# A two-layer transformer kernel: last batch in halves, residual loaded sooner, eight shared tiles ahead of the experts, first projections by groups of tiles

## Chip, cores and metric

The kernel is one program on one core of a Trainium2 chip. The time is the device time of one execution, in microseconds. The engines work from queues of their own: TensorE (PE, its weight loads are PEld), VectorE (DVE), ScalarE (ACT), GpSimd (POOL) and SyncE (SP), which only issues DMAs here. They wait for each other by semaphores.

## What is computed

Four residual steps on x of 4 batches, 512 rows and 256 columns, in fp32. Each is x = x + layernorm(f(layernorm(x))):

```python
x = x + ln(attn_with_memory(ln(x)))     # 16 heads, segments of 64
x = x + ln(moe(ln(x)))                  # the step of the first half of the change
x = x + ln(linear_attn(ln(x)))          # L1: the second half
x = x + ln(ln(x) @ (weight * scale_weight).T + bias)

# moe: 8 experts, top 1
logits = x @ router_w.T; top, id = top_k(logits, 1); gate = sigmoid(top)
routed = (silu(g) * u) @ w_down[id]     # g, u = split((x * gate) @ w_gate_up[id])
shared = (silu(g) * u) @ shared_down    # g, u = split(x @ shared_gate_up)
out = routed + shared

# L1 linear attention
q, k, v = x @ Wq.T, x @ Wk.T, x @ Wv.T
out = (q * cumsum(k * v, over the 512 rows) * 16 / 512) @ Wo.T
```

## The kernel before

The 2048 rows are 16 row tiles of 128 (NT = 16). A row tile holds four rows of each of the 32 segments, so every tile has rows of all four batches, and a column of the transposed x2 that belongs to batch 0 comes from every tile.

**Expert stage.** The routed rows are normalized, times their gate, and scattered to DRAM sorted by expert (`routed_rows`, L1043, on VectorE; 16 indirect DMAs of GpSimd, L635). They are read back as JOBS = 23 tiles of one expert each (L501). The shared expert runs over the 16 row tiles unsorted. All of it is one sequence of 39 tiles, numbered n: EARLY = 6 shared tiles, the 23 sorted ones, the last 10 shared ones (from LATE = 29). For a tile TensorE does gate_up (8 matmuls of 512 columns, L2015), the turn of the next tile's rows (L1935), down of the tile before (L2034) and the turn of this tile's hidden rows (L2026). ScalarE does silu (L1510) and the copies out of PSUM; VectorE does `hidden` (silu times up, L976) and `norm_row` (the normalized rows of a shared tile, L970). In `last_body` of VectorE (L1048) the order is written out by hand: hidden(2), place_rows, the 16 routed rows; norm_row(4) stands behind it (L1112).

**From the experts to x2.** When the last expert's outputs are stored, GpSimd gathers them by pairs of row tiles (L650). VectorE's `x2_work` (L1170) has three steps in one call, each for another pair: `norm_x2` of the pair two before, `make_x2` of the one before, `moe_sum` of this one. It is called behind hidden of every late tile from the third on (X2_FROM = 2), and the rest behind the last tile. TensorE turns the normalized pairs (`turn_x2`, L2172), X2_LAG = 5 tiles behind, ScalarE copies them to x2T.

**L1, per batch b.** `project(b, e)` makes k, v and q for half e of the columns, 512 rows wide (L2201); ScalarE copies k (L1627); `running_sums` on VectorE multiplies, sums along the rows and multiplies by q (L1194 to L1200); `project_o` (L2222) in two halves of two tiles; ScalarE sums its squares (L1632); VectorE scales them (L1209), GpSimd takes the power -0.5 (L629); `make_x3` adds the residual x2n (L1221) and takes statistics; `ln_apply` gives xn3 (L959); `turn_x3` (L2242), a copy (L1657), `ffn` (L2231), `take_ffn` (L1233), squares, scale, power, `make_x4` (L1245), and one store of the batch by SP (L517). SP loads the residual of batch b + 2 behind the store of batch b (L519). While one batch is in its norms, TensorE projects the next; for the last batch (b = 3) there is no next. All of TensorE's projections of batch 0 stand behind the last `turn_x2` and its copy.

Of the kernel before, what the change touches and what calls it, by code (L numbers as in the profile page):

```python
# [5 lines left out]
P = 128  # L6
# [3 lines left out]
NJ = S // P  # L10
# [7 lines left out]
EARLY = 3 * NT // 8  # L18
# [90 lines left out]
def sandwich(nc, dram, out):  # L109
    with ExitStack() as ctx:  # L110
# [272 lines left out]
        X2_FROM = 2  # L383
        X2_LAG = X2_FROM + 3

# [37 lines left out]
        def _(sp):  # L423
# [96 lines left out]
            for par in range(2):  # L520
                sp.wait_ge(x4_stored[par], 16 * (B // 2))
# [3 lines left out]
        def _(pool):  # L525
# [135 lines left out]
            for k in range(4 * NT, 4 * LNS, 4):  # L661
                rstds(k)


        @block.vector
        def _(dve):
# [376 lines left out]
            def routed_rows():  # L1043
                for t in range(NT):
# [67 lines left out]
            norm_row(4, 4, 0)  # L1112
# [23 lines left out]
            for n in range(3, EARLY):  # L1136
# [51 lines left out]
            def running_sums(b, e):  # L1188
# [4 lines left out]
                qb, kb, vbk = (work[0:3] if e == 0 else [work[3], flat[0], flat[1]])  # L1193
# [12 lines left out]
            def scales(ready, count, k, b, kind):  # L1206

                dve.wait_ge(ready, count)
                dve.tensor_scalar(lnv[:, k:k + NJ], sumsq[:, kind, b], 1.0 / D, EPS, ALU.mult, ALU.add).then_inc(ln_var, 1)  # L1209
                done[1] += 1  # L1210
                done[2] += NJ
                return k, done[1]

            def make_x3(b, stats):
# [5 lines left out]
                for x in range(NJ):  # L1220
                    dve.scalar_tensor_tensor(out=x3[:, m, x], in0=pair(mflat[x // 2])[:, x % 2], scalar=lnr[:, k + x:k + x + 1],  # L1221
                                             in1=x2n[:, m, x], op0=ALU.mult, op1=ALU.add).then_inc(o_used, 1)
                dve.wait_ge(o_used, NJ * (b + 1))
                return ln_stats(x3[:, m])

            def take_ffn(b):

                m = b % 2
                for jj in range(2):
                    dve.wait_ge(f_done, 2 * b + jj + 1)  # L1230
                    if b == 0:
                        dve.wait_ge(centred, 2)
                    dve.tensor_tensor(fout[:, m, 2 * jj:2 * jj + 2], pair(ffn_banks[jj]),  # L1233
                                      bias.unsqueeze(1).to_broadcast([P, 2, D]), ALU.add).then_inc(f_used, 1)

            def make_x4(b, stats):
# [7 lines left out]
                for x in range(NJ):  # L1244
                    ins = dve.scalar_tensor_tensor(out=x4[:, m, x], in0=fout[:, m, x], scalar=lnr[:, k + x:k + x + 1],  # L1245
                                                   in1=x3[:, m, x], op0=ALU.mult, op1=ALU.add)
                ins.then_inc(x4_ready, 1)

# [3 lines left out]
            for b in range(B + 1):  # L1252
                if b < B:
                    of_o = scales(o_squared, 2 * b + 2, done[2], b, 0)
                if b and b != B - 1:

                    take_ffn(b - 1)
                if b < B:
                    of_x3 = make_x3(b, of_o)
                if b == B - 1:  # L1260
                    take_ffn(b - 1)
                if b + 1 < B:
                    running_sums(b + 1, 0)
                if b:
                    of_f = scales(f_squared, 2 * b, done[2], b - 1, 1)
                if b < B:
                    ln_apply(xn3[:, b % 2], x3[:, b % 2], of_x3, xn3_ready)
                if b + 1 < B:
                    running_sums(b + 1, 1)
                if b:  # L1270
                    make_x4(b - 1, of_f)


        @block.scalar
        def _(act):
# [349 lines left out]
            def keys(b, e):  # L1625
                act.wait_ge(qkv_done[e], 3 * b + 1)
                act.copy(kbuf[:, e], (work[1] if e == 0 else flat[0])[:, 0:S]).then_inc(k_copied[e], 1)  # L1627
# [13 lines left out]
            def f_squares(b):  # L1641
                for jj in range(2):
                    act.wait_ge(f_used, 2 * b + jj + 1)
                    sum_squares(1, b, jj, fout[:, b % 2, 2 * jj:2 * jj + 2], f_squared)
# [3 lines left out]
            for b in range(B):  # L1648
                o_squares(b)
                if b:  # L1650
                    f_squares(b - 1)
                if b + 1 < B:
                    keys(b + 1, 0)
                    keys(b + 1, 1)
                for jj in range(2):
                    act.wait_ge(t3_done, 2 * b + jj + 1)
                    act.copy(x3T[:, b % 2, 2 * jj:2 * jj + 2].rearrange("p j d -> p (j d)"),  # L1657
                             mflat[jj][:, 0:2 * D]).then_inc(x3T_copied, 1)
            f_squares(B - 1)
# [3 lines left out]
        def _(pe):  # L1663
# [526 lines left out]
            for p in range(NT - EARLY - X2_LAG + 1, NT // 2):  # L2190
                turn_x2(p)

            def project(b, e):

                banks = [work[0], work[1], work[2]] if e == 0 else [work[3], flat[0], flat[1]]
                if b:

                    pe.wait_ge(vh_done[e], b)
# [6 lines left out]
            pe.wait_ge(x2T_copied, NT // 2)  # L2205
# [78 lines left out]
```

## Time and profile before

| | |
|---|---|
| median of 3 runs | 1190.91 us (1190.06 to 1192.79) |
| profiled execution | 1190.61 us, its span 1188.9 us |
| TensorE busy, granted clock | 1131.0 us (95%), 0.984 |
| VectorE, ScalarE, GpSimd busy | 745.3, 612.5, 236.5 us |
| attention layer | to about 835 us |
| expert stage | about 835 to 1092 us |
| L1 | 1092 to 1189 us |

The chain of work is followed back from the last instruction; its shares say which engine the span hangs on. A row of the timeline has the start, the busy time, the engine, the line of the kernel and the operation; in brackets the idle time ahead of it and who ended it. "x8" means that eight instructions are merged in the row. A tile of 512 columns in fp32 is two matmul instructions.

### The profile page before, as it was taken

Reading aid. Unit: us, or ns where it says so; the run is one execution under the profiler, and the core shown is the slowest. Engines: PE = TensorE matmul, PEld = TensorE weight load, DVE = VectorE, ACT = ScalarE, POOL = GpSimd, SP = SyncE. Lnnn points to the kernel's source line nnn. Section 1 sums busy time; section 2 is a strip of 40 time slices with the busy share of each in tenths; the row PEclk is TensorE's granted clock in tenths of the full one; section 3 lists DMA queues with packets and bytes.
Section 4 is the critical chain, followed back from the end, with each engine's and each line's share of the span. In section 5 each row is a group of like instructions: output and inputs, shape, how many; then the busy total and the mean of one; then the engine's idle time right before and its main releaser. Section 6 shows DMA issues by size and latency. Waiting matters only on the chain.

```text
span 1188.9 us, 21672 instructions
## 1 busy us (share of the span) xinstructions
PE 1131.0 (95%) x7828; PEld 831.1 (70%) x7828; DVE 745.3 (63%) x2053; ACT 612.5 (52%) x1496; POOL 236.5 (20%) x271
## 2 busy tenths in 40 slices
PE   5989999999999999999999999999879999997995
PEld 3667887878878788787887878878556666664554
DVE  4776677877778777787777877785512111286574
ACT  5556657566575665756656566566323333332222
POOL 4212111121121211212112121110140100252111
PEclk9989999999999999999999999999989999998998
DMA  9000000000000000000000000032921111022012
GB/s 313 15 1 15 15 1 19 1 19 18 2 19 1 19 19 2 19 2 19 18 2 18 2 19 6 1 108 76 364 78 41 45 49 41 31 76 85 1 35 71
DMA packets 44232, 50.17 MB, mean 42 GB/s; under 512 B 3449, under 2 KB 39937, under 8 KB 44001
## 3 DMA queue, kind: packets, MB, share of 16 engines
q1 hardware_dynamic: 41488, 41.57, 10.7%
q0 software_dynamic: 2640, 7.21, 1.8%
q8 instruction: 66, 1.08, 0.4%
q14 instruction: 38, 0.30, 0.1%
HBM read 36.45 MB, written 12.32 MB: 41 GB/s over the span
## 4 chain that ended last, share of the span: by engine, by line
PE 89%; DVE 6%; issue 2%; POOL 1%; DMA 1%; ACT 1%; POOLq 0%; DVEq 0%; SPq 0%; ACTq 0%
PE work L1709 19%; PE work L2015 10%; PE work L1803 10%; PE work L1727 10%; PE readp L1818 9%; PE memp L1840 6%; PE memp L2034 5%; PE work L1753 3%; PE work L1779 3%; PE work L1739 3%; PE work L1791 2%; PE work L2201 1%; PE memp L2026 1%; PE work L1763 1%; POOL rows_by_expert L635 1%
## 5 line engine op out<-in xcount | busy, mean ns | idle before, releaser
L559 POOL TENSOR_TENSOR arena<-arena,ones_s 128x512 f32<-128x512 f32 x128 | 135.4, 1063 | 620.8 <-ACT arena L1317 428.3
L1709 PE MATMUL work<-arena,wqkv 128*128 128x512 f32 x512 | 240.9, 603 | 0.7 <-ACT arena L1290 0.7
L1338 ACT ACTIVATE arena<-readp,rden 64x128 f32<-64x128 f32 x448 | 162.3, 362 | 68.7 <-DVE rden L728 62.6
L1709 PEld LDWEIGHTS work<-arena,wqkv 128*128 128x128 f32 x512 | 90.0, 191 | 81.5 <-issue 76.6
L2015 PE MATMUL work<-arena 128*128 (+1 forms) x312 | 140.5, 592 | 0.6 <-issue 0.6
L734 DVE SCALAR_TENSOR_TENSOR delta<-readp,rden,arena 64x128 f32<-64x128 f32 x384 | 134.4, 350 | 9.6
L1317 ACT COPY arena<-work 128x512 f32<-128x512 f32 x128 | 74.8, 584 | 123.6 <-PE work L1709 123.2
L801 DVE SCALAR_TENSOR_TENSOR arena<-arena 128x512 f32<-128x512 f32 (+1 forms) x192 | 91.0, 509 | 62.3 <-POOL arena L559 38.4
L1818 PEld LDWEIGHTS readp<-mem,arena 128*128 128x128 f32 x896 | 112.7, 192 | 24.3 <-issue 23.2
L1727 PE MATMUL work<-wqkv,arena 128*128 128x128 f32 x1024 | 127.8, 278 | 0.0
L976 DVE TENSOR_TENSOR arena<-arena,work 128x512 f32<-128x512 f32 x39 | 26.8, 688 | 159.3 <-ACT arena L1510 159.3
L1818 PE MATMUL readp<-mem,arena 128*128 128x129 f32 x896 | 120.6, 277 | 1.4 <-issue 1.4
L1727 PEld LDWEIGHTS work<-wqkv,arena 128*128 128x128 f32 x1024 | 119.3, 192 | 3.3 <-issue 0.5
L1803 PE MATMUL work<-arena 128*128 128x256 f32 x512 | 117.9, 388 | 0.0
L1803 PEld LDWEIGHTS work<-arena 128*128 128x128 f32 x512 | 114.7, 306 | 0.3 <-ACT arena L1378 0.3
L2015 PEld LDWEIGHTS work<-arena 128*128 128x128 f32 x312 | 55.9, 189 | 57.1 <-issue 57.1
L1349 ACT COPY mem<-memp 128x258 f32<-128x258 f32 x224 | 72.9, 378 | 22.2 <-PE memp L1840 17.2
L1510 ACT ACTIVATE arena<-work 128x512 f32<-128x512 f32 x39 | 23.3, 597 | 110.8 <-PE work L2015 110.8
L2034 PE MATMUL memp<-arena 128*128 (+1 forms) x312 | 76.8, 389 | 0.2 <-ACT arena L1514 0.2
L1324 ACT ACTIVATE arena<-work 128x512 f32<-128x512 f32 x128 | 75.8, 605 | 0.0
L1840 PE MATMUL memp<-delta,arena 64*128 64x129 f32 x768 | 69.3, 299 | 5.8 <-DVE delta L734 5.8
L1840 PEld LDWEIGHTS memp<-delta,arena 64*128 64x128 f32 x768 | 50.9, 188 | 30.3 <-issue 28.8
(188 smaller groups left out, 1534.5 us busy)
## 6 DMA issues: line engine op xcount, KB each, us to landing
arena<-in_L_ffn_w_gate_up_dram SPq DMA_DIRECT2D x8, 1024.0 KB, 14.1
arena<-in_L_ffn_w_down_dram SPq DMA_DIRECT2D x8, 512.0 KB, 12.3
arena<-rows_by_expert SPq DMA_DIRECT2D x23, 128.0 KB, 2.0
outputs_by_expert<-arena POOLq DMA_DIRECT2D x23, 128.0 KB, 2.0
arena<-in_L_attn_x_dram SPq DMA_DIRECT2D x4, 512.0 KB, 5.7
wqkv<-in_L_attn_Wq_dram SPq DMA_DIRECT2D x16, 128.0 KB, 2.5
wqkv<-in_L_attn_Wk_dram SPq DMA_DIRECT2D x16, 128.0 KB, 2.4
wqkv<-in_L_attn_Wv_dram SPq DMA_DIRECT2D x16, 128.0 KB, 2.4
```

The lines of the kernel that those rows point to most:

```text
L559: pool.tensor_tensor(plus1[:, qk], raw[:, qk, g], ones_s[:].to_broadcast([P, S]), ALU.add).then_inc(plus1_done[c], 1)
L734: ins = dve.scalar_tensor_tensor(out=delta[o, p, 0:DK], in0=readp[r][k, p, 0:DK], scalar=rden[k, i % 2, b:b + 1], in1=vb[n.par][o, g, jj + ...
L801: ins = dve.scalar_tensor_tensor(out=a, in0=a, scalar=1.0, in1=x, op0=ALU.min, op1=ALU.max)
L1324: act.activation(sigma_places(1 - n.par, g, qk), like(work[k][:], qk), ACT.Exp).then_inc(freed[k], 1)
L1338: ins = act.activation(fromm[own(r + p), g % 2, jj + r], readp[r][o, p, 0:DK], ACT.Copy, scale=rden[o, i % 2, b:b + 1])
L1709: ins = pe.matmul(w[:], wqkv[:, m, qk, x], xT[:, x, g], start=(x == 0), stop=(x == DC - 1))
L1727: ins = pe.matmul(w[:, j * P:(j + 1) * P], xT[:, c, g, j * P:(j + 1) * P], wqkv[:, m, 2, c], start=(c == 0), stop=(c == DC - 1))
L1803: ins = pe.matmul(w[:, 0:D], tokens[:, c], wo[:, c], start=(c == 0), stop=(c == H - 1))
L1818: ins = pe.matmul(readp[r][:, p, 0:MEM], sqk[n.par][:, g, 2 * (jj + p) + r], mem[:, 2 * r + p, 0:MEM], start=True, stop=True)
L1840: ins = pe.matmul(memp[r][:, p, 0:MEM], skt[n.par][own(r), g, jj + p], rhs, start=(i == 0 and p == 0), stop=False, skip_group_check=True)
L2015: ins = pe.matmul(work[2 * par + half][:], xj[:, par, c * P:(c + 1) * P], up_part(wshared)[:, c, half * F:(half + 1) * F] if e is SHARED e ...
L2034: ins = pe.matmul(mflat[1][:, 0:D], hcol[:, par, k * P:(k + 1) * P], down_part(wshared)[:, k] if e is SHARED else wexp_flat[:, ds(e * EXPE ...
```

## The change

- EARLY is 8 instead of 6: eight shared tiles stand ahead of the sorted ones and eight behind.
- On VectorE place_rows comes before hidden(2), norm_row(4) before the routed rows, and the routed rows are done in two parts of eight with hidden(3) and norm_row(5) between them.
- X2_FROM is 1 instead of 2 (so X2_LAG is 4): x2_work begins in the second late tile.
- Batch 0's projections are split by columns: those of the first 12 row tiles (for one of the six, 14) are issued ahead of and between the last two turns of x2, the rest behind the last. Two of the six results lie in other PSUM banks.
- SP loads the residual of batch b + 2 as soon as x3 of batch b is made, ahead of the store of batch b.
- The last batch goes through scale, power, x3, norm, turn, ffn, squares, x4 and store in halves of two tiles. On VectorE batch 2's ffn results are taken between batch 3's norms, and batch 2's x4 stands ahead of batch 3's ffn result.

```diff
-EARLY = 3 * NT // 8
+EARLY = NT // 2
-        X2_FROM = 2
+        X2_FROM = 1
+        first_banks = [[work[0], work[3]], [work[1], mflat[0]], [work[2], flat[(NT // 2 + X2_LAG + LATE) % 2]]]
...
-            for b in range(B):
+            for b in range(B - 1):
+                if b + 2 < B:
+                    sp.wait_ge(o_used, NJ * (b + 1))
+                    sp.dma_start(x2n[:, b % 2], x2_v[b + 2]).then_inc(x2n_loaded[b % 2], 16)
                 sp.wait_ge(x4_ready, b + 1)
                 sp.dma_start(out_v[b], x4[:, b % 2]).then_inc(x4_stored[b % 2], 16)
-                if b + 2 < B:
-                    sp.dma_start(x2n[:, b % 2], x2_v[b + 2]).then_inc(x2n_loaded[b % 2], 16)
+            for jj in range(2):
+                sp.wait_ge(x4_ready, B + jj)
+                sp.dma_start(out_v[B - 1][:, 2 * jj:2 * jj + 2], x4[:, last, 2 * jj:2 * jj + 2]).then_inc(x4_stored[last], 16)
...
+                place_rows()
                 hidden(2, 0)
-                place_rows()
-                routed_rows()
+                norm_row(4, 4, 0)
+                routed_rows(0, NT // 2)
+                hidden(3, 1)
+                norm_row(5, 5, 1)
+                routed_rows(NT // 2, NT)
...
+            b = B - 1
+            of_o0 = scales(o_squared, 2 * b + 1, b, 0, 0, 2)
+            of_o1 = scales(o_squared, 2 * b + 2, b, 0, 2, 2)
+            of_x30 = make_x3(b, of_o0, 0, 2)
+            of_x31 = make_x3(b, of_o1, 2, 2)
+            normed(b, of_x30, 0, 2)
+            take_ffn(b - 1, 0)
+            normed(b, of_x31, 2, 2)
+            take_ffn(b - 1, 1)
+            of_f = scales(f_squared, 2 * b, b - 1, 1)
+            make_x4(b - 1, of_f)
+            take_ffn(b, 0)
+            of_f0 = scales(f_squared, 2 * b + 1, b, 1, 0, 2)
+            take_ffn(b, 1)
+            make_x4(b, of_f0, 0, 2)
+            of_f1 = scales(f_squared, 2 * b + 2, b, 1, 2, 2)
+            make_x4(b, of_f1, 2, 2)
...
+            o_squares(B - 1)
+            for jj in range(2):
+                turned_x3(B - 1, jj)
+                f_squares(B - 2, jj)
+            for jj in range(2):
+                f_squares(B - 1, jj)
...
+            x2T_groups = x2T[:, :, 0:S].rearrange("p c (g x) -> p c g x", g=NSEG)
+            def project_first(w, e, t0, t1, count=False):
+                bank = first_banks[w][e][:, 0:S].rearrange("p (g x) -> p g x", g=NSEG)[:, :, 4 * t0:4 * t1]
+                for c in range(DC):
+                    ins = pe.matmul(bank, wqkvT[:, w, c, e * P:(e + 1) * P], x2T_groups[:, c, :, 4 * t0:4 * t1],
+                                    start=(c == 0), stop=(c == DC - 1))
+                if count:
+                    ins.then_inc(qkv_done[e], 1)
+            there = NT - 4
...
+            pe.wait_ge(x2T_copied, there // 2)
+            project_first(1, 0, 0, there)
+            project_first(2, 0, 0, there)
+            project_first(0, 0, 0, there)
+            turn_x2(NT // 2 - 2)
+            project_first(1, 1, 0, there)
+            project_first(0, 1, 0, there)
+            pe.wait_ge(x2T_copied, NT // 2 - 1)
+            project_first(2, 1, 0, NT - 2)
+            turn_x2(NT // 2 - 1)
+            pe.wait_ge(x2T_copied, NT // 2)
+            for w in (1, 2, 0):
+                project_first(w, 0, there, NT, True)
+            project_first(1, 1, there, NT, True)
+            project_first(2, 1, NT - 2, NT, True)
+            project_first(0, 1, there, NT, True)
...
-            pe.wait_ge(x2T_copied, NT // 2)
-            project(0, 0)
-            project(0, 1)
...
+            project_o(B - 1)
+            ffn(B - 2, 0)
+            ffn(B - 2, 1)
+            for jj in range(2):
+                turn_x3(B - 1, jj)
+                ffn(B - 1, jj)
```

## Rows read from the trace of the kernel before

**Rows 1.** The page's part 4: the chain that ended last, by engine.
```profile
PE 89%; DVE 6%; issue 2%; POOL 1%; DMA 1%; ACT 1%; POOLq 0%; DVEq 0%; SPq 0%; ACTq 0%
```
**Rows 2.** The timeline of 852 to 886.5 us, from routing to the first expert.
```profile
852.67 0.69 DVE L976 TENSOR_TENSOR arena<-arena,work 128x512 f32<-128x512 f32 x1 [1.76 <-ACT arena L1510]
...
855.99 5.38 DVE L1045 TENSOR_SCALAR arena<-Y,lnm,arena 128x256 f32<-128x256 f32 x16
...
857.28 1.21 POOL L635 DMA_INDIRECT rows_by_expert<-arena  x1 [17.92 <-DVE arena L1045]
...
861.74 0.69 PE L1935 MATMUL readp<-ident,arena 128*128 128x128 f32 x2 [3.98 <-DVE arena L970]
...
876.99 0.96 POOL L635 DMA_INDIRECT rows_by_expert<-arena  x1 [0.30 <-issue]
...
881.60 0.69 PE L1935 MATMUL readp<-ident,arena 128*128 128x128 f32 x2 [6.61 <-DMA arena<-rows_by_expert]
...
885.73 1.02 PE L2015 MATMUL work<-arena 128*128 x2
```
**Rows 3.** The timeline of VectorE from 1070 us: last pairs of x2, first running sum.
```profile
1074.26 0.73 DVE L959 TENSOR_SCALAR arena<-arena,lnm,lnr 128x256 f32<-128x256 f32 x2
...
1076.83 0.69 DVE L1156 TENSOR_TENSOR arena<-arena 128x512 f32<-128x512 f32 x1
...
1084.43 0.69 DVE L1156 TENSOR_TENSOR arena<-arena 128x512 f32<-128x512 f32 x1 [1.21 <-ACT arena L1518]
...
1086.24 0.73 DVE L959 TENSOR_SCALAR arena<-Y,lnm,lnr 128x256 f32<-128x256 f32 x2
1087.24 0.73 DVE L959 TENSOR_SCALAR arena<-arena,lnm,lnr 128x256 f32<-128x256 f32 x2 [0.26 <-POOL lnr L629]
...
1098.80 0.69 DVE L1194 TENSOR_TENSOR arena<-arena,work 128x512 f32<-128x512 f32 x1 [7.35 <-PE work L2201]
...
1100.79 0.69 DVE L1200 SCALAR_TENSOR_TENSOR arena<-arena,work 128x512 f32<-128x512 f32 x1
```
**Rows 4.** The timeline of TensorE: last turn of x2, projections, first project_o.
```profile
1091.51 1.11 PE L2172 MATMUL readp<-ident,arena 128*128 128x128 f32 x4 [3.36 <-DVE arena L959]
1093.36 7.05 PE L2201 MATMUL work<-arena,wqkv 128*128 128x512 f32 x12 [0.74 <-ACT arena L1608]
...
1106.77 3.69 PE L2222 MATMUL memp<-arena 128*128 128x256 f32 x16 [1.21 <-DVE arena L1200]
```
**Rows 5.** The timeline of 1159.3 us to the end: the last batch.
```profile
1160.18 3.69 PE L2222 MATMUL memp<-arena 128*128 128x256 f32 x16 [0.33 <-ACT arena L1657]
...
1166.93 1.66 DVE L1221 SCALAR_TENSOR_TENSOR arena<-memp,lnr,arena 128x256 f32<-128x256 f32 x4 [1.98 <-DMA arena<-residual]
...
1170.42 0.68 DVE L1233 TENSOR_TENSOR arena<-work,arena 128x512 f32<-128x512 f32 x1
...
1172.95 1.38 DVE L959 TENSOR_SCALAR arena<-arena,lnm,lnr 128x256 f32<-128x256 f32 x4
...
1173.74 1.97 PE L2242 MATMUL memp<-ident,arena 128*128 128x128 f32 x8 [6.41 <-DVE arena L959]
...
1183.75 1.67 DVE L1245 SCALAR_TENSOR_TENSOR arena<-arena,lnr 128x256 f32<-128x256 f32 x4 [1.12 <-POOL lnr L629]
```
**Rows 6.** The timeline of TensorE: gates of two late shared tiles.
```profile
1043.05 3.60 PE L2015 MATMUL work<-arena 128*128 128x512 f32 x8
...
1068.74 2.74 PE L2015 MATMUL work<-arena 128*128 128x512 f32 x6
```
**Rows 7.** GpSimd's timeline: the second gather of the expert outputs.
```profile
1029.57 0.97 POOL L650 DMA_INDIRECT arena<-outputs_by_expert,arena  x1 [0.30 <-issue]
```
**Rows 8.** The DMA view of 840 to 1189 us: median us to landing.
```profile
out_dram<-arena SPq DMA_DIRECT2D x4, 512.0 KB, 3.1
...
arena<-outputs_by_expert,arena POOLq DMA_INDIRECT x16, 2.8
```
**Rows 9.** Windows of 1 us: busy us of each engine, granted clock, DMA share, GB/s.
```profile
1172.00:1173.00 1.00, 0.00 (x0) 0.00 (x0) 0.13 (x2) 0.84 (x5) 0.00 (x0) 0.50 0.00 0
```

More of the change, by code:

```diff
@@ L1134, in centre @@
                     .then_inc(centred, 1)
-            for n in range(3, EARLY):
+            for n in range(4, EARLY):
                 hidden(n, n % 2)
@@ L1247, in make_x4, with normed @@
                 ins.then_inc(x4_ready, 1)
+            def normed(b, stats, x0=0, n=NJ):
+                ln_apply(xn3[:, b % 2, x0:x0 + n], x3[:, b % 2, x0:x0 + n], stats, xn3_ready, n)
             running_sums(0, 0)
             running_sums(0, 1)
[L1252 to L1263, printed above, removed]
-                if b:
[L1265 to L1269, printed above, removed]
+            for b in range(B - 1):
+                of_o = scales(o_squared, 2 * b + 2, b, 0)
+                if b:
+                    take_ffn(b - 1, 0)
+                    take_ffn(b - 1, 1)
+                of_x3 = make_x3(b, of_o)
+                running_sums(b + 1, 0)
+                if b:
+                    of_f = scales(f_squared, 2 * b, b - 1, 1)
+                normed(b, of_x3)
+                running_sums(b + 1, 1)
@@ L2246, in _, with ffn @@
-            for b in range(B + 1):
-                if b < B:
-                    project_o(b)
-                if b:
-                    ffn(b - 1)
-                if b + 1 < B:
-                    project(b + 1, 0)
-                    if b:
-                        pe.wait_ge(f_used, 2 * b)
-                    project(b + 1, 1)
-                if b < B:
-                    turn_x3(b)
+            def ffn(b, jj):
+                pe.wait_ge(x3T_copied, 2 * b + jj + 1)
+                if b:
+                    pe.wait_ge(f_used, 2 * b - 1 + jj)
+                for x in range(2):
+                    for c in range(DC):
+                        ins = pe.matmul(ffn_banks[jj][:, x * D:(x + 1) * D],
+                                        x3T[:, b % 2, 2 * jj + x, c * P:(c + 1) * P],
+                                        wofT[:, 1, c], start=(c == 0), stop=(c == DC - 1))
+                ins.then_inc(f_done, 1)
@@ new lines, in turn_x3 @@
+            def turn_x3(b, jj):
+                pe.wait_ge(xn3_ready, NJ * b + 2 * jj + 2)
+                pe.wait_ge(o_used, NJ * b + 2 * jj + 2)
+                for x in range(2):
+                    for c in range(DC):
+                        ins = pe.transpose(mflat[jj][:, (x * DC + c) * P:(x * DC + c + 1) * P],
+                                           xn3[:, b % 2, 2 * jj + x, c * P:(c + 1) * P], ident[:])
+                ins.then_inc(t3_done, 1)
+            for b in range(B - 1):
+                project_o(b)
+                if b:
+                    ffn(b - 1, 0)
+                    ffn(b - 1, 1)
+                project(b + 1, 0)
+                if b:
+                    pe.wait_ge(f_used, 2 * b)
+                project(b + 1, 1)
+                turn_x3(b, 0)
+                turn_x3(b, 1)
```

115 lines of the change are left out of this document (54 added, 61 removed).

## The prediction

> **What bounds the kernel now.** I read the chain of work that ended last first: TensorE holds 89% of it [rows 1]. A change of order can then gain only where TensorE stands still or runs at its lower clock, and where, after its last matmul, the other engines work the chain off. The list of TensorE's waits after 780 us has three such places, and I read the timeline around each. (a) Between the routing and the first expert tile: 3.98 us for the row tile that VectorE normalizes behind the 16 routed rows, then 6.61 us for the sorted rows [rows 2]. (b) Between the last shared tile and the first project_o: VectorE's norms of the last pairs, six projections of batch 0, two running sums [rows 3, 4]. (c) The last batch, where nothing of another batch lies beside it: TensorE waits 6.41 us for the norm of x3, and 13.4 us pass from there to the end of x4 [rows 5]. The change works on all three. Elsewhere TensorE is busy (its tiles stand 5.83 us apart: 27 of them from the gate at 885.73 to that at 1043.05 [rows 2, 6]), so an unchanged stretch only shifts.
>
> **The profiled execution** spans 1188.9 us and took 1190.61 us, 1.7 around it; the median of the three runs is 1190.91. I subtract from 1190.61.
>
> **(a) Eight shared tiles first, norm_row(4) ahead of the routed rows.** The number of tiles stays; two of them fill the holes. VectorE now does place_rows before hidden(2). It is 2.7 us: hidden(2) starts at 852.67 and takes 0.6, and the routed rows follow at 855.99 [rows 2]. It now starts at 850.9, since VectorE was idle for 1.76 us before hidden(2), and ends at 853.65. hidden(2) then releases TensorE at 854.3, where it could go on after its down at 853.7: plus 0.6. TensorE has all it needs after that: norm_row(4) is ready before gate_up(3) ends. Gates 3 to 7 run 5.83 apart from 854.8, gate 7 from 878.1, and the turn of sorted tile 0 stands at 881.5. Are the rows there? The routed rows begin at 854.6 instead of 855.99; the first scatter went out 1.29 us after that start, the last of 16 began 19.7 us after the first and the turn followed 4.6 us later [rows 2]. The second eight rows wait for hidden(3) but are ready by 863, long before GpSimd asks for the ninth. So the rows are there at 880.2, 1.3 us before TensorE asks. The first expert's gate follows a turn by 2.4 us at full clock (5.83 less 3.43; a gate's row says 3.60 with the tail of its last matmul [rows 6]) and not by 4.13, as after the long hole [rows 2]. It starts at 883.9 against 885.73: 1.8 us sooner, with two shared tiles done that no longer follow the experts. If the cover of 1.3 us fails, the delay counts one for one, plus 1.7 of lower clock.
>
> A rule against this part: five to eight of the scatters would now be issued beside VectorE's tensor_scalar rows in two bursts. In the trace the scatters beside those rows are barely longer: the first, amid the rows, took 1.21 us, the last, alone, 0.96, and all 15 steps were 1.31 each [rows 2]. The Trainium skill ("SBUF — State Buffer", Who interferes with whom) says that such a VectorE operation can take a port pair that GpSimd needs for its descriptors and that the other then fully blocks; by that rule the two bursts (2.7 and 3.1 us) could put the last scatter up to 5.8 us later. The trace sides against a full block, since the first scatter went out 4 us before the rows ended; rival 3 has the price.
>
> **(b) Late tiles.** The first late gate moves from 1019.7 (885.73 and 23 tiles) to 1017.9. The pair work x2_work starts in the second late tile instead of the third. Its gathers move with the last expert: the second goes out at 1027.7 and lands 2.8 us on [rows 7, 8], 1030.5; its sum takes 1.8 us (1084.43 to 1086.24 [rows 3]), and hidden needs VectorE only at 1033.8. That holds, with 1.5 us over. From there each late tile after does what the tile before it did in the kernel before: the gate at 1043.05 [rows 6] becomes the gate of tile 11 at 1035.4, a shift of 7.65. So the last tile's gate is at 1068.74 less 7.65, 1061.1. But one step of pair work more is left over when the tiles end, and VectorE does it alone. It begins the sum of pair 6 at 1076.83 less 7.65, 1069.2; a sum with its norm's wait for GpSimd takes 2.81 (1084.43 to 1087.24), making x2 of a pair 2.57 (1074.26 to 1076.83), the last x2 to TensorE's turn 4.27 (1087.24 to 1091.51) [rows 3, 4]. 1069.2 + 2.81 + 2.57 + 2.81 + 4.27 = 1081.6 for the last turn, which was at 1091.51. A stretch that could have given 13.9 gives 9.9.
>
> **Projections by tiles.** 512 columns of one w and e take four matmuls of 0.43 us (a gate's 3.43 over 8), 1.72; they were 12.2 us after the last turn, two of it lower clock [rows 4]. Now three of 384 columns (1.29 each) start when pair 5 is turned and copied, 1073.1, and end at 1077.0; the turn of pair 6 stands at 1077.1 (1069.2 + 2.81 + 2.57 + 1.81 of the next sum + 0.73 of the norm); two more and one of 448 columns end at 1081.7, just as pair 7 comes. Turn and copy take 1.35 at full clock, then twenty matmuls of 128 columns and four of 64, about 2.8 us. The key projection comes first; key copy and start of VectorE follow 2.5 us after 1081.6 with it, at 1084.2, and VectorE's two running sums take 2.68 each back to back (1098.80 to 1100.79 plus 0.69) [rows 3]: 1089.6, project_o at 1089.75. It was at 1106.77: 17.0 us sooner. No row shows an operand read in runs of 48 columns or a bank written so: I take it as plain columns. The bounds are nothing (a matmul cannot beat its columns) and twice the 10.9 us of these matmuls.
>
> **The clock.** TensorE runs at either 2.4 or 1.2 GHz. Its granted clock is 0.50 after 5 us of the long wait in the last batch [rows 9], and the matmuls behind each idle stretch of 3.36, 3.98, 6.41 and 6.61 us take longer; the one of 1.21 did nothing (16 matmuls in 3.69, 0.22 each) [rows 2, 4, 5]. A fall cost 1.4 us (861.74), 1.7 (881.60), 1.9 (1093.36), and 2.5 from 1173.74 on. The two falls in (a) go with their stretches. New ones: about 3.85 us idle from 1085.9 to project_o(0), all on the path: plus 1.9. And 1.8 + 0.8 us around the turn of pair 5, between the bounds: 0 or 1.7 (half speed then pushes the later turns), I take 0.8. project_o(0) comes 17.0 - 1.9 - 0.8 = 14.3 us sooner. Batches 0 to 2 keep their order on every engine, and move with it.
>
> **(c) Last batch,** in the times of before, project_o(3) at 1160.18 [rows 5]. Before, make_x3 waited until 1166.93 for the residual, of which only 0.85 us is a loss: VectorE had been idle for 1.98, and a scale's power takes 1.12 of that anyway, as at 1183.75. The load now goes out behind the store of batch 0, some 18 us sooner, and is free. On SP it stands ahead of the store of its own turn, which waits longer anyway. With halves: both scales are done at 1164.9 (the second blocks VectorE until then); x3 of two tiles 0.83 (1.66 for four) and their statistics 0.92, twice, then a norm of 0.69 [rows 5]: the turn at 1169.4, not 1173.74. Turn and copy 1.3, ffn of a half 1.73, turn and copy 1.3, and ScalarE's squares of batch 2's second half, which stand behind that copy, 0.9 (before, both halves' lay between the first take_ffn, done at 1171.1, and the norm at 1172.95): 1174.6. Scale and power (1.3) and x4 (1.67) of batch 2: 1177.6. Only then take_ffn 0.6, squares 0.9, scale and power 1.1, x4 half 0.83: 1181.0; the second half's power 1.0 and x4 0.83: 1182.85, where it was 1185.42. So the ffn is sooner by more than x4 is: x4 of batch 2 is what comes late next. The last store has half the bytes; 512 KB landed in 3.1 us [rows 8], I take off 0.4, with 0 and 1.5 as bounds. Together 3.0. TensorE now idles 2.2 and 0.7 us there, between the bounds again: a fall would cost 1.7 to 2.6 of it, I take 0.9. Gain 2.1.
>
> **Sum:** 14.3 + 2.1 = 16.4; 1190.61 - 16.4 = 1174.2.
>
> **Rivals.**
> 1. The clock never falls in the new gaps, or only at project_o(0): 17.0 - 1.9 + 3.0 = 18.1, or 20.0 without any: 1170.6 to 1172.5. For it: none of the gaps but one reaches 3.36 us. Against it: two of them stand close together with little work between. Chance 0.24.
> 2. It falls in all three, and project_o(0) runs wholly at half speed (3.45 us more): 17.0 - 3.5 - 1.7 + 0.5 = 12.3, 1178.3; milder forms from 1176. Three of the four long gaps above waited for a norm, and the new ones do too. The Trainium skill ("TensorE: Matmul & The Clock Gate", HAM oscillation) says that bursts with waits between them are throttled again and again, which speaks for this rival. Chance 0.17.
> 3. The sorted rows are late, or the gathers of pair 0 hold VectorE beyond 1033.8: the cover is 1.3 and 1.5 us. Each us beyond counts, plus the fall of 1.7: 1175.5 up, and with both bursts blocking GpSimd to their ends (5.8 - 1.3 + 1.7 = 6.2) 1180.4. Chance 0.08.
> 4. The change doesn't take the projections off the path: VectorE's pair work runs slower at the end than summed, or the split matmuls cost more than their columns. With twice the 10.9 us, about 9 of them on the path: 1183. Chance 0.04.
> 5. Slower than before: the strided projections. To eat 16.4 us and 2.4 more they must cost 2.7 times their plain 10.9 us; from there the kernel is slower, at three times by some 3 us, 1194. Nothing in the trace speaks for it but that it isn't shown. Chance 0.02.
> The forecast itself, 1172.5 to 1176: 0.45.
>
> The range goes from 1170.3 to 1179.0. A measurement of this kernel tells 0.2% (2.4 us) from no change; only the end of rival 4 and rival 5 come near it: faster 0.96, same 0.02, slower 0.02.
>
> **What would show it.** (a) No wait before the first sorted turn, the first expert gate near 883.9, scatters ending near 876.6. (b) The last turn of x2 near 1081.6, project_o(0) near 1092 with the lower clock in it, 1089.8 without; VectorE busy without a break from 1069 to 1081 but for two waits of 1 us on GpSimd. (c) The first turn of batch 3's x3 9.2 us after project_o(3), x4 done 22.7 us after it (25.2 before). I would be wrong if TensorE waits for the DMA before the experts, if 384 columns take more than 0.35 us, or if the chain of the last batch goes through ffn at half speed.

## Result, and the profile after

The changed kernel takes 1179.25 us (median of 4 runs, 1178.65 to 1180.57), the kernel before in the same comparison 1190.49 (4 runs, 1189.77 to 1192.79): a ratio of 0.9904, 95% interval 0.9887 to 0.9921. It is faster by 11.2 us. The forecast was 16.4 us, and 1179.25 lies just above the range. The profiled execution spans 1176.9 us and took 1178.65.

The three views of the kernel after that answer to those of before. First the page's busy shares, the granted clock in 40 slices, and the chain:

```profile
PE 1131.7 (96%) x7852; PEld 833.4 (71%) x7852; DVE 745.7 (63%) x2056; ACT 612.4 (52%) x1496; POOL 238.1 (20%) x274
...
PEclk9999999999999999999999999999999999998997
...
PE 91%; DVE 6%; ACT 1%; issue 1%; DMA 0%; POOL 0%; POOLq 0%; DVEq 0%; ACTq 0%
```

A slice is 29.4 us. The clock dips in slices 37 (1059 to 1089 us: the turn of pair 5 and the projections behind it) and 40 (the last batch); the dip at the first project_o is too short to move its slice's digit. Then TensorE's waits after 780 us (who waited for whom, us in total, times, longest):

```profile
PE memp L2287 <- DVE arena L1216: 5.7, 4, 3.8
PE memp L2307 <- DVE arena L970: 2.3, 1, 2.3
PE readp L2213 <- DVE arena L970: 2.0, 1, 2.0
```

The stalls of 3.98 and 6.61 us in the expert stage [rows 2] are gone, and so is the one of 6.41 [rows 5]. What stands in their place, and in that of the two waits of 3.10 and 3.36 us ahead of the last turns of x2, are three gaps of more than 1.3 us: 2.0 ahead of the turn of pair 5, 3.8 ahead of project_o(0), 2.3 ahead of batch 3's turn. TensorE's timeline, as [rows 2], [rows 4] and [rows 5]:

```profile
847.54 3.60 PE L2056 MATMUL work<-arena 128*128 128x512 f32 x8
...
880.84 0.38 PE L1976 MATMUL readp<-ident,arena 128*128 128x128 f32 x2
...
883.23 3.17 PE L2056 MATMUL work<-arena 128*128 x7
...
1060.76 3.60 PE L2056 MATMUL work<-arena 128*128 128x512 f32 x8
...
1071.63 0.66 PE L2213 MATMUL readp<-ident,arena 128*128 128x128 f32 x4 [1.98 <-DVE arena L970]
1073.03 7.10 PE L2237 MATMUL work<-arena,wqkv 128*128 128x384 f32 x12 [0.74 <-ACT arena L1641]
1079.97 0.60 PE L2213 MATMUL readp<-ident,arena 128*128 128x128 f32 x4
1080.40 1.48 PE L2237 MATMUL memp<-arena,wqkv 128*128 128x384 f32 x4
...
1084.55 0.60 PE L2213 MATMUL readp<-ident,arena 128*128 128x128 f32 x4
...
1097.86 5.31 PE L2269 MATMUL work<-arena,wqkv 128*128 128x512 f32 x12
...
1147.74 3.69 PE L2287 MATMUL memp<-arena 128*128 128x256 f32 x16 [0.33 <-DVE arena L1216]
...
1157.20 0.87 PE L2307 MATMUL memp<-ident,arena 128*128 128x128 f32 x4 [2.31 <-DVE arena L970]
1158.74 3.78 PE L2297 MATMUL work<-arena 128*128 128x256 f32 x8 [0.68 <-ACT arena L1683]
1162.32 1.06 PE L2307 MATMUL memp<-ident,arena 128*128 128x128 f32 x4
1164.06 3.78 PE L2297 MATMUL readp<-arena 128*128 128x256 f32 x8 [0.68 <-ACT arena L1683]
```

The twelve matmuls of 384 columns behind the turn of pair 5 take 0.58 us each, the four after 1080.40 take 0.33 (their row has 1.48 with the last one's tail). Both halves of the last ffn (two rows of 3.78) run at half speed. The windows say why: the columns are stretch, sum, busy us of PE, PEld, DVE, ACT and POOL, then granted clock, DMA share and GB/s.

```profile
1071.00:1072.00 1.00, 0.37 (x3) 0.37 (x4) 0.74 (x3) 0.00 (x0) 0.78 (x1) 1.00 0.00 0
1072.00:1073.00 1.00, 0.29 (x3) 0.05 (x1) 0.97 (x3) 0.66 (x2) 0.00 (x0) 0.58 0.00 0
1073.00:1079.00 6.00, 5.97 (x10) 3.24 (x11) 5.53 (x18) 0.00 (x0) 1.86 (x2) 0.50 0.12 44
1079.00:1081.00 2.00, 2.00 (x10) 1.31 (x9) 1.16 (x6) 0.40 (x2) 0.69 (x1) 1.00 0.37 131
...
1093.00:1098.00 5.00, 5.00 (x17) 4.14 (x17) 0.00 (x0) 0.84 (x4) 0.00 (x0) 0.69 0.00 0
1156.00:1158.00 2.00, 0.80 (x4) 0.47 (x4) 1.97 (x9) 0.00 (x0) 0.79 (x1) 0.88 0.00 0
1158.00:1167.00 9.00, 7.65 (x20) 5.82 (x20) 2.03 (x7) 2.78 (x10) 1.01 (x1) 0.50 0.00 0
```

The clock is still 1.00 through the wait of 2.0 us; it falls behind the short turn that follows (0.58 in 1072 to 1073), while TensorE waits another 0.74 us for the copy.

Last, VectorE in the last batch:

```profile
1158.30 0.69 DVE L1251 TENSOR_TENSOR arena<-readp,arena 128x512 f32<-128x512 f32 x1
1164.84 0.17 DVE L1226 TENSOR_SCALAR lnv<-sumsq 128x4 f32<-128x4 f32 x1 [5.85 <-ACT arena L1666]
1166.13 1.67 DVE L1264 SCALAR_TENSOR_TENSOR arena<-arena,lnr 128x256 f32<-128x256 f32 x4 [1.12 <-POOL lnr L636]
1167.72 0.68 DVE L1251 TENSOR_TENSOR arena<-work,arena 128x512 f32<-128x512 f32 x1
...
1172.13 0.88 DVE L1264 SCALAR_TENSOR_TENSOR arena<-arena,lnr 128x256 f32<-128x256 f32 x2 [0.81 <-POOL lnr L636]
```

VectorE is idle for 5.85 us before the scale of batch 2's second sum, because ScalarE's squares stand behind the copy of the second turn, and that behind a slow ffn.

**A ruler for all runs.** Profiles of different kernels differ by up to 2.7 us where none of them is changed: gate_up(2) starts between 847.5 and 850.2. So I compare stretches: from gate_up(2) (848.33 before) to a late gate, from there to project_o(0) and to the first matmul behind it, from that to project_o(3), and from there to the span's end. The late gate is that of the last tile in the kernels with X2_FROM = 1 (1060.76 after). Before, it is that of the last tile but one (1068.74, [rows 6]), behind which VectorE has as many steps of pair work left; the last tile's gate is 6.3 us further on:

```profile
1075.04 3.60 PE L2015 MATMUL work<-arena 128*128 128x512 f32 x8
```

The stretch from the matmul behind project_o(0) to project_o(3) is 49.88 us in each of the 14 kernels of the table, within 0.01. The first one is 220.41 before, 213.22 after and 213.2 in all the others. The rest (us; "12x384" is the row of the twelve matmuls):

| kernel | median us | gate to project_o(0) | gate to what follows it | 12x384 | project_o(3) to end |
|---|---|---|---|---|---|
| before | 1190.5 | 38.03 | 41.56 | | 28.72 |
| forecast | 1174.2 | 29.45 | 34.88 | | 26.62 |
| after | 1179.25 | 31.89 | 37.10 | 7.10 | 29.16 |
| w_last | 1177.56 | 30.36 | 36.47 | 5.57 | 26.70 |
| w_pair5 | 1177.35 | 29.00 | 34.00 | 4.20 | 29.31 |
| w_all | 1173.24 | 29.00 | 32.53 | 4.20 | 26.73 |
| u_whole | 1178.29 | 31.92 | 37.13 | 7.12 | 27.42 |
| u_proj | 1183.43 | 37.19 | 40.72 | | 29.41 |
| b_eight | 1183.40 | 37.37 | 40.90 | | 29.93 |
| r_sq | 1178.08 | 31.89 | 37.06 | 7.01 | 27.54 |
| r_all | 1170.27 | 29.00 | 32.52 | 4.20 | 24.40 |
| w_whole6 | 1172.30 | 28.99 | 32.52 | 4.20 | 25.91 |
| r_one | 1169.78 | 29.00 | 32.52 | 4.20 | 24.40 |
| r_ord | 1169.87 | 29.00 | 32.52 | 4.20 | 23.31 |
| r_top | 1168.51 | 29.00 | 32.53 | 4.20 | 23.39 |

### The profile page after: what moved, and what is told of

Same layout as the page of the kernel before. It is cut to its first block, busy times and chain, and to the rows that moved or that the text cites. A ratio compares the mean times of both kernels' runs of the same rounds, so it can differ in the third digit from the quotient of the medians.

```text
span 1176.9 us, 21734 instructions
## 1 busy us (share of the span) xinstructions
PE 1131.7 (96%) x7852; PEld 833.4 (71%) x7852; DVE 745.7 (63%) x2056; ACT 612.4 (52%) x1496; POOL 238.1 (20%) x274
## 4 chain that ended last, share of the span: by engine, by line
PE 91%; DVE 6%; ACT 1%; issue 1%; DMA 0%; POOL 0%; POOLq 0%; DVEq 0%; ACTq 0%
PE work L1750 19%; PE work L2056 11%; PE work L1844 10%; PE work L1768 10%; PE readp L1859 9%; PE memp L1881 6%; PE memp L2075 5%; PE work L1794 3%; PE work L1820 3%; PE work L1780 3%; PE work L1832 2%; PE memp L2287 1%; PE memp L2067 1%; PE work L1804 1%; PE work L2269 1%
## 5 line engine op out<-in xcount | busy, mean ns | idle before, releaser
L2075 PE MATMUL memp<-arena 128*128 (+1 forms) x312 | 74.2, 379 | 0.2 <-ACT arena L1547 0.2
```

Source lines behind the costliest of these rows:

```text
L2075: ins = pe.matmul(mflat[1][:, 0:D], hcol[:, par, k * P:(k + 1) * P], down_part(wshared)[:, k] if e is SHARED else wexp_flat[:, ds(e * EXPE ...
```

## The experiments

**Theory:** the shortfall is TensorE's clock, which falls in gaps of 2.0 and 2.3 us and stays low for longer than was reckoned. **Rivals:** the matmuls of 384 columns are slow by their layout, or the halves of the last batch are not worth what was summed, whatever the clock.

**1. Hold the clock with matmuls that are thrown away.** A filler is a matmul of 512 columns on data that are there, into a bank that a later matmul overwrites:

```diff
+            def keep_warm(bank, n):
+                for _ in range(n):
+                    pe.matmul(bank, ident[:], up_part(wshared)[:, 0, 0:S], start=True, stop=True)
...
+            keep_warm(work[2][:], 2)      # w_pair5, w_all: ahead of the turn of pair 5
+            keep_warm(flat[0][:], 4)      # w_all: ahead of project_o(0)
+            keep_warm(work[0][:], 2)      # w_last, w_all: ahead of batch 3's first turn
```

> The changed kernel plus two such matmuls ahead of the turn of pair 5 of x2. Theory: the first three projections of 384 columns took 6.9 us and not 3.9 since the clock fell in that gap; the strided operand costs nothing. Filled, the twelve matmuls take 0.33 us each, the last turn of x2 is VectorE-bound again, 3 us sooner, and the time is 1176.2. Rival, that runs of 48 columns are what is slow: they keep 0.58 each at a granted clock of 1.00, 1179.2.

Measured: 1177.35 us (1177.09 to 1178.12), ratio 0.9888 (0.9873 to 0.9904). Its row of the twelve matmuls (with the added lines, L2237 is L2242):

```profile
1074.38 4.20 PE L2242 MATMUL work<-arena,wqkv 128*128 128x384 f32 x12 [0.75 <-ACT arena L1641]
```

4.20 us instead of 7.10, with the same operands and the same bank: the rival of the layout is out. Here a matmul that reads in runs of 48 columns and writes a bank so costs its columns (0.33 us for 384; 0.43 for a plain one of 512). The fall cost 2.9 us, and all of it was on the path (29.00 to project_o(0) instead of 31.89). The median is 1.2 us above the theory's 1176.2 and 1.9 below the rival's.

> The changed kernel plus two matmuls of 512 columns (1.7 us) whose result nobody reads, issued on TensorE behind batch 2's ffn, ahead of the wait for the first turn of batch 3. Theory: the last batch gained nothing (29.2 us from the last project_o to the end, 28.7 before) because the clock fell in the gap of 2.3 us and stayed at the lower level through both ffn halves. With the gap filled the turn takes 0.6, each half of ffn 1.9 and not 3.8, the scale of batch 2's ffn starts 14.4 us after project_o and not 17.1, and the end comes 2.7 us sooner: 1176.5. Rival, that the order of VectorE and ScalarE in the last batch sets the end whatever the clock: the ffn rows get shorter, the end stays, 1179.2.

Measured: 1177.56 us (1176.50 to 1177.94), ratio 0.9886 (0.9871 to 0.9901). The last batch takes 26.70 us instead of 29.16:

```profile
1158.55 0.66 PE L2312 MATMUL memp<-ident,arena 128*128 128x128 f32 x4 [0.59 <-DVE arena L970]
1159.88 1.99 PE L2302 MATMUL work<-arena 128*128 128x256 f32 x8 [0.68 <-ACT arena L1683]
...
1162.99 1.99 PE L2302 MATMUL readp<-arena 128*128 128x256 f32 x8 [0.68 <-ACT arena L1683]
```

One filled gap, and both ffn halves run in 1.99 us. The fall cost 2.46 us there. The median is 1.1 us above what was expected, though the stretches are as short as they should be; this profile reached gate_up(2) 2.0 us later than that of the kernel after.

> Fillers in all three new gaps: two ahead of pair 5's turn, four behind batch 0's projections (a gap of 3.85 us ahead of project_o(0)), two in the last batch. Theory: the falls were the whole miss; 3.0 + 1.7 + 2.7 = 7.4 us, 1171.9. Rival: one fall taken away only moves to the next gap, and the sum is less than the parts; 1175 or more.

Measured: 1173.24 us (1172.78 to 1173.84), ratio 0.9851 (0.9838 to 0.9865). All three falls together cost 4.57 us up to the successor of project_o(0) (37.10 less 32.53) and 2.43 in the last batch: 7.0 us. The median fell by 6.0 and stands 1.3 us above the theory's 1171.9. With the fillers the granted clock is 1.00 in both stretches; so it reads in r_all, which has the same ones:

```profile
1075.00:1077.00 2.00, 1.83 (x6) 1.14 (x7) 1.93 (x7) 0.11 (x1) 0.28 (x1) 1.00 0.16 57
...
1154.00:1158.00 4.00, 2.73 (x14) 2.08 (x14) 2.71 (x8) 2.19 (x9) 0.87 (x2) 1.00 0.00 0
```

So the clock is the greater part of the shortfall: the forecast had taken 3.6 us for the three falls. It is not all of it. Without any fall the prediction had 20.0 us (its rival 1), and the stretches of w_all are 18.2 shorter than before; the missing 1.8 us are not the clock's.

**2. What the halves give.** u_whole is the kernel after with its last batch whole again, in all of scales, norms, turns, ffn and store.

> The changed kernel with the last batch whole again (norms, turns, ffn, squares, x4 and one store of four tiles, as before the change); the residual stays sooner, all else stays. Theory: halves gave nothing here, since each ffn half now waits at the lower clock; whole, the last batch is 28.7 less 0.85 us of the residual's wait, 27.9, against 29.2 in halves: the time is 1178.0. Rival, that halves gain what their shorter chain promises (1.7 us or more beside the residual): 1181 or more.

Measured: 1178.29 us (1177.90 to 1179.63), ratio 0.9897 (0.9882 to 0.9912). The last batch takes 27.42 us, 1.7 less than with halves. Its turn comes 12.77 us after project_o(3), before 13.56 [rows 5]: the residual's sooner load is worth 0.79, forecast at 0.85. But u_whole also has both squares of batch 2 ahead of the copies on ScalarE, as the kernel before had. Part 3 shows that this order alone is worth 1.6 us, and r_sq, in halves with it, takes 27.54: at the lower clock the halves themselves give nothing and cost nothing (0.1), and the 1.7 us are ScalarE's order. With the clock held it is otherwise. w_whole was to show that:

> The kernel after with its last batch whole again (the residual's load stays sooner) and the clock held in all three gaps by filler matmuls: 2 ahead of the turn of pair 5, 4 ahead of project_o(0), 11 ahead of the turn of batch 3 (their results are overwritten). It is the fair comparison with r_all (halves, clock held, 1170.3: x4 done 20.5 us after project_o(3), the end 24.4 after it). Theory A (the halves are worth what overlaps when TensorE runs at full clock, not what was forecast): x4 done at +22.3 us, which is +23.95 of the whole batch at the lower clock less 1.6 for its turn and ffn, and the end 3.5 behind it: 1.4 us more than r_all, 1171.7. Theory B (the forecast's full 3.0 us for the halves): 1173.3. Theory C (the halves gain nothing even so, their extra scales and waits eat it): 1170.3 or less.

Measured: 1175.43 us (1174.88 to 1176.02), ratio 0.9862 (0.9847 to 0.9877). A filler takes 0.86 us, not 0.43, as fp32 makes two instructions of it; eleven took 9.6 us and held the turn up until 16.4 us after project_o(3), 3.6 behind its norm. That run says nothing of the halves. With six:

```diff
-            keep_warm(work[0][:], 11)
+            keep_warm(work[0][:], 6)
             turn_x3(B - 1, 0)
```

> w_whole with 6 fillers ahead of the turn of batch 3 in place of 11 (11 took 9.6 us there, so 6 take 5.2 and end at about +12.2 us from project_o(3), ahead of the norm at +12.8). Theory A: turn at +12.8, x4 done at +22.3, 3.5 to the end: 25.8 us after project_o(3) against 24.4 in r_all, so the halves are worth 1.4 us in the last batch when the clock is held: 1171.7. Theory B (the forecast's 3.0 us): 27.4, 1173.3. Theory C (nothing): 24.4, 1170.3.

Measured: 1172.30 us (1170.87 to 1173.28), ratio 0.9835 (0.9821 to 0.9848); turn at +12.78, x4 done at +22.50, end at +25.91. Against r_all (below), which has halves and the same order of squares, 24.40: the halves are worth 1.5 us, as theory A had it, and only with the clock held.

**3. ScalarE's order.** r_sq moves one copy behind both squares:

```diff
-            for jj in range(2):
-                turned_x3(B - 1, jj)
-                f_squares(B - 2, jj)
+            turned_x3(B - 1, 0)
+            f_squares(B - 2, 0)
+            f_squares(B - 2, 1)
+            turned_x3(B - 1, 1)
```

> The kernel after, with one order changed on ScalarE in the last batch: both f_squares of batch 2 go ahead of the copy of batch 3's second turn. In the kernel after, the scale of batch 2's second sum waits for squares that stand behind that copy, VectorE is idle for 5.85 us before it (scale at +17.1 us from project_o(3)), and x4 of batch 3 ends at +25.3. Theory A (the chain through this order on ScalarE sets the end, the prediction's own step): the scale of batch 2 comes 3 to 4 us sooner, x4 of batch 2 (1.67) falls into VectorE's idle time, the ffn of the second half sets the end, and x4 ends at about +23.5: 1177.5. Theory B (TensorE's lower clock alone sets the end, the second ffn half is the last thing either way): under 0.5 us, 1179.

Measured: 1178.08 us (1177.08 to 1178.63), ratio 0.9885 (0.9870 to 0.9900); last batch 27.54 us instead of 29.16, x4 done at +23.7. VectorE's rows show x4 of batch 2 in what was the idle time:

```profile
1160.28 0.17 DVE L1226 TENSOR_SCALAR lnv<-sumsq 128x4 f32<-128x4 f32 x1 [1.38 <-ACT arena L1666]
...
1161.57 1.68 DVE L1264 SCALAR_TENSOR_TENSOR arena<-arena,lnr 128x256 f32<-128x256 f32 x4 [1.12 <-POOL lnr L636]
```

The order alone held 1.6 us (theory A). w_pair5 says the same from the other side. There the clock came back ahead of the second half of the last ffn, and yet the last batch took 29.31 us: batch 2's scale still waited for the squares behind the copy.

```profile
1162.49 1.99 PE L2303 MATMUL readp<-arena 128*128 128x256 f32 x8 [0.68 <-ACT arena L1683]
```

> The kernel after with the order of r_sq and with all three sets of filler matmuls (2 ahead of the turn of pair 5, 4 ahead of project_o(0), 2 ahead of the first turn of the last batch; their results are overwritten). The fillers alone gave 1173.2, x4 done 22.8 us after project_o(3). Theory A: with x4 of batch 2 in VectorE's idle time the chain is turn, copy, ffn, turn, copy, ffn, take_ffn, squares, scale, x4: +20 us or less, so 1170.0. Theory B: with the clock held, VectorE is the bound in the last batch and only the place of the 1.67 us changes: within 0.7 us of 1173.2.

Measured: 1170.27 us (1170.16 to 1171.73), ratio 0.9821 (0.9807 to 0.9834). x4 is done at +20.5: 2.3 us less than w_all. That is theory A (x4 was expected at +20), and the time is as expected to 0.3 us.

**4. The parts by themselves.** u_proj has the projections of batch 0 whole behind the last turn; b_eight is the kernel before with eight shared tiles, VectorE's new order and X2_FROM = 1 alone.

> The kernel after, with batch 0's projections whole and behind the last turn of x2, as before the change; the other parts stay. The last turn comes at 1081.4 to 1081.6, where VectorE has the norm, as the prediction had it, without the matmuls of 384 columns ahead of it (it was at 1084.55 with them, at the lower clock). Before, project_o(0) came 15.3 us after the last turn (1091.51 to 1106.77), two of it lower clock: so 1096.8 here against 1092.65. Theory A (the split of the projections is worth what stands behind the last turn, less the fall that it brings): 1183 to 1184. Theory B (the split is eaten by its falls of clock): 1179 to 1180.

Measured: 1183.43 us (1182.48 to 1184.28), ratio 0.9927 (0.9913 to 0.9940). Theory A. Without the matmuls ahead of it the last turn stands 20.73 us behind the last gate; the forecast had 20.5, the kernel after 23.79, since there it was queued behind slow matmuls:

```profile
1077.84 1.11 PE L2213 MATMUL readp<-ident,arena 128*128 128x128 f32 x4 [4.58 <-DVE arena L970]
1082.32 1.12 PE L2213 MATMUL readp<-ident,arena 128*128 128x128 f32 x4 [3.36 <-DVE arena L970]
1084.17 8.26 PE L2237 MATMUL work<-arena,wqkv 128*128 128x512 f32 x12 [0.74 <-ACT arena L1641]
```

The split is worth 3.6 us (40.72 less 37.10) as the kernel after has it. The 8.2 us to the kernels with the clock held (32.52) are not all the split's, since u_proj runs its projections at the lower clock too: 8.26 us for twelve matmuls that take 5.31 at full clock. Less these 3 us, the split with the clock held on both sides is worth about 5 us by estimate; u_proj with fillers was not run.

> The kernel before, with part (a) alone: eight shared tiles first, the new order of VectorE around the routed rows, and the pair work of x2 one late tile sooner. Projections, last batch and residual stay as before. Theory A (part (a) is worth the first expert tile 1.8 us sooner and one late tile, less the one pair step that VectorE then does alone): last turn of x2 at 1081.5 to 1082.5 instead of 1091.5, everything behind it as before, so 1190.6 - 9.5 = 1181.0. Theory B (the part is worth its two holes in TensorE's work alone, with their lower clock): 3.98 + 6.61 + 3.1 = 13.7 less the lost 1.3: 1178.5. Theory C (what the late stretch gets, it gives back while VectorE works the pairs off): 1188.

Measured: 1183.40 us (1182.85 to 1184.99), ratio 0.9927 (0.9914 to 0.9941). None of its three theories is hit; it is 2.4 us slower than A. The stretch from gate_up(2) to the successor of project_o(0) shortens by 7.9 us (7.2 of it up to the table's late gate). Of the 1.6 us missing, 1.4 are the first twelve projections, 8.43 us instead of 7.05 [rows 4], at the lower clock for longer; and its last batch is 1.2 us longer than before, 1.0 of it because VectorE waited longer for the residual that this kernel still loads late (2.97 us, before 1.98 [rows 5]), so that the norm came later:

```profile
1085.17 8.43 PE L2204 MATMUL work<-arena,wqkv 128*128 128x512 f32 x12 [0.74 <-ACT arena L1611]
...
1167.92 1.97 PE L2245 MATMUL memp<-ident,arena 128*128 128x128 f32 x8 [7.40 <-DVE arena L959]
```

TensorE's wait was 6.41 before [rows 5]. Against u_whole, whose turn comes 12.77 us after project_o(3), the late load costs 0.8 us in the kernel before and 1.8 here.

**5. The rest of the last batch.** r_ord is r_all with one swap on VectorE:

```diff
-            make_x4(b - 1, of_f)
             take_ffn(b, 0)
+            make_x4(b - 1, of_f)
```

> r_all with one swap on VectorE in the last batch: take_ffn(3,0) ahead of make_x4 of batch 2 (1.68 us), which then lies in the time in which ScalarE squares. Theory A (what is left is VectorE's order): take_ffn(3,0) moves from +15.3 us after project_o(3) to about +13, take_ffn(3,1) to +16, when its ffn is done, x4 ends at +19.4 instead of +20.5: 1169.2. Theory B (the second half's ffn sets the end in either order): x4 ends within 0.3 us of +20.5: 1170.3.

Measured: 1169.87 us (1168.43 to 1170.88), ratio 0.9812 (0.9799 to 0.9825); x4 done at +19.45. Theory A, to 0.05 us in the trace; the 1.1 us show as 0.4 in the medians, as 1.1 in the ratios.

> r_all with one last store of 512 KB in place of two of 256 KB; the norms and products stay in halves. In the kernels with two stores the span ends 3.87 us after the last x4, in those with one 3.5, though 256 KB landed in 2.1 us and 512 KB in 3.1. Theory A (the end waits for something that a second store adds, not for its bytes): the end comes 3.5 us after x4: 1169.9. Theory B (the tail behind the landing, 1.8 us, belongs to something else in these kernels, and the bytes count on top): the end comes 4.9 us after x4: 1171.3.

Measured: 1169.78 us (1169.37 to 1171.86), ratio 0.9821 (0.9808 to 0.9834). x4 is done at +20.53 and the span ends at +24.4: 3.87 us behind x4, as with two stores. Both theories fall.

> r_ord with one last store of 512 KB. Theory A (the best order of the last batch: x4 done at +19.45 us after project_o(3), as in r_ord, and nothing lost by one store, 3.85 to the end, as in r_one): 1169.4, the same as r_ord within 0.3 us. Theory B (in r_one, 512 KB on one store cost what it saved elsewhere): the end 3.5 or 4.9 us after x4.

Measured: 1168.51 us (1168.44 to 1170.71), ratio 0.9811 (0.9798 to 0.9825). x4 done at +19.45, the end 3.94 behind it; theory A. This is the fastest kernel of the study: 22.6 us under the kernel before in the same comparison (1191.16), 10.7 under the median of the kernel after. Its lead over r_ord is within what their intervals leave open.

## Why the prediction was right and wrong

**Right.** Part (a): no wait before the first sorted turn (880.84 has no bracket). The first expert gate comes 35.69 us after gate_up(2), before 37.40: 1.71 sooner, forecast 1.8. The scatters amid VectorE's rows take 0.97 to 1.26 us, alone 0.96, and the last begins 27.2 us after gate_up(2): the rows were there. Nor did a gather hold the tiles up: VectorE waited 1.79 us for one, and the table's late gate came 7.2 us sooner (forecast 7.65; between the last gates themselves it is 13.5, forecast 13.9). Part (b) without the clock: 28.65 us from the last gate to project_o(0) were forecast, 29.00 is what every kernel with fillers ahead of pair 5 shows. So it is with the last batch: x4 was forecast 22.7 us after project_o(3) if no fall came, and w_all has it at 22.8. Clock at project_o(0): 1.9 forecast, 1.7 measured (5.21 to its successor, 3.53 at full clock); the 1.9 read behind 1093.36 held the tail of a last matmul, and from start to start that fall is 1.7 too. Batches 0 to 2 only shift: 49.88 us each time. (In the table the forecast's 1.9 lies between project_o(0) and its successor.)

**Wrong**, from the largest term down. The first two are falls that were named and sized too small; in the third the mechanism fails:

- "1.8 + 0.8 us around the turn of pair 5 ... 0 or 1.7, I take 0.8": 2.9 us (w_pair5). The bound was wrong too. It was read from falls behind which TensorE went on without a break and got its clock back; here it held through all of twelve long matmuls, though TensorE was busy there too (5.97 of 6 us), and the turns of pairs 6 and 7 stood queued behind. Why it held so long stays open. 2.1 us over.
- "TensorE now idles 2.2 and 0.7 us there ... 1.7 to 2.6 of it, I take 0.9": the idle times were forecast to 0.1 us, the fall came and cost 2.46 (w_last). 1.6 over. It also fed back: slow ffn, late second turn, late copy, and behind the copy the squares for batch 2's scale, which stood at +17.1 us where 14.4 was forecast, and with the fillers at +14.7.
- "The last store has half the bytes ... I take off 0.4": the landing did shorten, 2.1 us against 3.1 [rows 8], and the end comes 0.4 us later behind x4, not sooner: the end does not follow the landing (r_one). 0.8 over.
- The rest is small: 0.45 in the late tiles, 0.35 from the last gate to project_o(0), 0.2 in the last batch.

Together 2.1 + 1.6 + 0.8 + 1.0, less 0.2 at project_o(0), is 5.3. By the table the stretches say 0.45 + 2.22 + 2.54 = 5.2. This profile was 0.79 us ahead of that of before at gate_up(2), which leaves 4.4: the span of 1176.9 less the 1172.5 that belongs to 1174.2. Of the rivals the second is what happened, in part: a fall in all three gaps. Its 1178.3 is near the measured time with some luck. It has 3.5 us at project_o(0), where 1.7 were lost, and 1.7 at pair 5, where 2.9 were. Both of the prediction's last two signs of being wrong appeared: 384 columns took 0.58 us, though by the clock and not by their layout, and the chain of the last batch went through ffn at half speed.

The step that failed, with 3.7 of the 5.3 us, is the price of the falls: between "no fall" and "a fall" I took the middle, twice, for gaps of about 2 us, though no row shows half a fall. The fall should have been taken whole, at its price for the work behind it. The list of four long waits also left out one that stood in the trace before, and in which the clock fell too (rows of the kernel before: its window, then the turn, 1.11 us for what takes 0.60 at full clock):

```profile
1086.00:1087.00 1.00, 0.00 (x0) 0.00 (x0) 0.94 (x4) 0.00 (x0) 0.59 (x1) 0.72 0.00 0
...
1087.03 1.11 PE L2172 MATMUL readp<-ident,arena 128*128 128x128 f32 x4 [3.10 <-DVE arena L959]
```

So the wait of 3.36 us that followed was no fresh fall: the clock was still down from this one. One reading of the prediction is off without any term resting on it: from 1173.74 to the end of x4 at 1185.42 it is 11.7 us, not 13.4.

The Trainium skill ("TensorE: Matmul & The Clock Gate", HAM oscillation) says that bursts of matmuls with waits between them are throttled again each time. These traces agree: the clock fell behind each of the three waits (granted 0.50 in 1073 to 1079 and in 1158 to 1167, 0.69 in 1093 to 1098). The Trainium skill ("SBUF — State Buffer", Who interferes with whom) says of VectorE's 2-port perf modes that the engine that comes second fully blocks. Whether these rows ran in such a mode no run shows, and the traces show no full block: 0.97 to 1.26 us a scatter beside the rows, 0.96 alone.

## What to carry over

When a change cuts a long wait of TensorE into short ones, price the work behind each short one at half clock first: here gaps of 2.0 and 2.3 us cost 2.9 and 2.5 us, more than themselves, and eight matmuls that compute nothing gave back 6 us. Split a stage in halves only once that is done, then look at the order in which the other engines queue the halves: one copy and one x4 moved on ScalarE and VectorE were worth 1.6 to 2.3 and 1.1 us. And compare kernels by stretches of the trace, since here an unchanged stretch repeats to 0.01 us while medians of four or five runs do not tell 1 us.

## What the runs showed unexpectedly

- The clock can stay at half through a stretch in which TensorE is far from idle: 9 us of the last batch with TensorE busy for 7.65 are granted 0.50, and 6 us with 5.97 busy.
- The same fall costs more or less by the run, with the same code: 12x384 took 7.10, 7.12 and 7.01 us, but 5.57 in w_last, which is changed only behind it; project_o(0) cost 5.21 and, in w_last, 6.11. The first twelve projections of 512 columns behind a wait of 3.36 us took 7.05 us before, 8.43 in b_eight and 8.26 in u_proj. What decides how long a fall lasts isn't shown.
- The span ends 3.4 to 3.5 us behind the last x4 in kernels with the last batch whole, and 3.9 in those with halves, whether the last store has 256 KB (landing in 2.1 us) or, in r_one and r_top, 512 KB. r_one has the one store of 512 KB of u_whole and still ends 0.4 us later behind x4, so neither the bytes nor the number of stores alone make the difference. What does set it isn't known; nothing here was run that would tell.
